# Loading attention probabilities after the next logits, in a convolution with attention on Trainium2

## The edit

The loads of the probabilities go from right behind the regroup to the end of the SP step. They are then those of unit t+2 instead of t+1, and wait for the logits of unit t+3. The logits of a unit wait on TensorE for the stored probabilities of the unit before it. The fourth part of the combine, and its evacuation by VectorE, move ahead of the logits and of the first half of the softmax.

```diff
--- before.py
+++ after.py
@@ -275,9 +275,13 @@
                 sp.dma_start(dst, tl[:, k]).then_inc(s_as, 16)
 
             def load_probs(t):
-
-                k = ring(t, 2)
-                wait(sp, s_as, lin(t, 16, 16))
+                k = ring(t, 2)
+                if isinstance(t, int) and t == NT - 1:
+                    wait(sp, s_as, 16 * NT)
+                    wait(sp, s_c, 4 * (t - 1))
+                else:
+
+                    wait(sp, s_l, lin(t, 1, 2))
                 for n in range(GT + 1):
                     lo, hi = max(0, 2 * n - 2), min(GR, 2 * n + 1)
                     at = ring(t, 3) * SCR + n * NA + (lo - (2 * n - 2)) * PF
@@ -304,12 +308,12 @@
             def step(t):
                 if present(t + 1):
                     move_v(sp, t + 1, 0, NG // 2)
-                if present(t + 1):
-                    load_probs(t + 1)
                 if present(t + 2):
                     store_probs(t + 2)
                 if present(t + 5) and not (isinstance(t, int) and t + 5 < 2):
                     load_x(t + 5)
+                if present(t + 2):
+                    load_probs(t + 2)
 
             run(sp, step)
 
@@ -445,6 +449,7 @@
                 k = ring(t, 2)
                 wait(pe, s_pu, lin(t, 1, 1))
                 wait(pe, s_sm, lin(t, SM, 1 - SM))
+                wait(pe, s_as, lin(t, 16))
                 for n in range(2):
                     for a in range(2):
                         last = nc.tensor.matmul(psl[:, n, 0:NA // 2], pooled[:, k, a],
@@ -506,10 +511,9 @@
                     v_group(t + 2, 1)
                 if here:
                     combine(t, 2)
+                    combine(t, 3)
                 if present(t + 3):
                     logits(t + 3)
-                if here:
-                    combine(t, 3)
                 if ahead:
                     v_group(t + 2, 2)
                 if present(t + -1):
@@ -738,10 +742,9 @@
                     res_add(t + -1, 0)
                 if here:
                     y_out(t, 2)
+                    y_out(t, 3)
                 if present(t + 3):
                     softmax_in(t + 3)
-                if here:
-                    y_out(t, 3)
                 if behind:
                     res_add(t + -1, 1)
                 if present(t + 3):
```

## The program it belongs to

```python
# x: (B, H, W, C); K = 3, S = 2, heads = 8, kk = 9, hd = 32, h = w = 128
xn = group_norm(x, G=32)
a = mean_pool_2x2(xn).reshape(B, h * w, C) @ attn_w.T + attn_b
a = softmax(a.reshape(B, h * w, heads, kk, kk).transpose(0, 2, 1, 3, 4) * hd ** -0.5)
cols = unfold(xn, K, pad=1, stride=S)            # 9 taps of every window
v = einsum('blpi,poi->blpo', cols, conv_w.reshape(kk, C, C))
o = einsum('bnlpq,bnlqd->bnlpd', a, v)           # "combine"
y = fold(o, (H, W), K, pad=1, stride=S) @ proj_w.T + proj_b
return x + y
```

## Where the time went without the edit

| what | value |
|---|---|
| time, median of 3 runs | 5069.82 us |
| the profiled execution's own time, its span | 5096.31 us, 5094.5 us |
| granted TensorE clock, mean | 0.996 |
| PE busy | 4476.4 us (88%) |
| DVE busy | 3567.5 us (70%) |
| POOL, ACT busy | 2187.8 us (43%), 1570.7 us (31%) |
| shares of the chain that ended last | PE 59%, SP queue 21%, DMA 10% |
| of these, SP queue issuing loads of probabilities, the regroup | 11%, 10% |
| PE waiting at the combine for loads of probabilities | 83.9 us in 108 waits |
| SP queue waiting with the regroup for v | 613.0 us in 253 waits |

### Its profile

One profiled execution on the slowest core, in us unless ns is written; L12 is line 12 of the kernel. 1 busy time (PEld: TensorE's weight loads), 2 busy tenths in 40 slices (PEclk: granted clock), 3 DMA queues, 4 the chain that ended last, 5 costly groups with the idle time before them and its releaser, 6 DMA issues.

```text
span 5094.5 us, 150314 instructions
## 1 busy us (share of the span) xinstructions
PE 4476.4 (88%) x56848; PEld 3590.9 (70%) x56848; DVE 3567.5 (70%) x6996; ACT 1570.7 (31%) x3334; POOL 2187.8 (43%) x1807
## 2 busy tenths in 40 slices
PE   0003999999999999999999999999999999999998
PEld 0002777777777777777777777777777777777776
DVE  7887666666666766666766767667667666776774
ACT  0001333333333333333333333333333333333332
POOL 0002444444444444444444544444444444444443
PEclk9999999999999999999999999999999999999999
DMA  9784777787778877777778877778778777877785
GB/s 360 308 351 161 224 224 226 226 229 228 226 221 228 230 223 221 228 219 228 228 226 230 232 225 226 227 224 229 223 218 229 223 230 228 231 229 225 225 228 166
DMA packets 1000694, 1179.74 MB, mean 232 GB/s; under 512 B 416580, under 2 KB 863944, under 8 KB 995784
## 3 DMA queue, kind: packets, MB, share of 16 engines
q1 hardware_dynamic: 715400, 607.59, 39.8%
q0 software_dynamic: 110656, 402.70, 24.3%
q10 hardware_dynamic: 174080, 160.50, 13.8%
HBM read 627.02 MB, written 220.18 MB: 166 GB/s over the span
## 4 chain that ended last, share of the span: by engine, by line
PE 59%; SPq 21%; DMA 10%; issue 5%; DVE 4%; ACT 1%; DVEq 0%; POOL 0%; ACTq 0%
PE psv L424 23%; PE psc L466 15%; PE psp L477 12%; SPq L286 11%; SPq L231 10%; PE psl L450 8%; DMA agvg<-scr_probs 6%; DMA agvg<-in_x 4%; DVE res L616 2%; ACT vtok L567 1%; PE psx L486 1%; DVE slab L616 1%; DVE slab L623 1%; DVE agvg L652 0%; DVEq L616 0%
## 5 line engine op out<-in xcount | busy, mean ns | idle before, releaser
L466 PE MATMUL psc<-agvg 126*32 126x78 f32 x40960 | 1204.0, 251 | 122.9 <-DMA agvg<-scr_probs 83.9
L466 PEld LDWEIGHTS psc<-agvg 126*32 126x32 f32 x40960 | 962.3, 112 | 416.5 <-issue 375.4
L367 POOL TENSOR_TENSOR res<-res,pb 128x1024 f32<-128x1024 f32 (+1 forms) x256 | 640.4, 2502 | 1331.7 <-DVE res L725 1315.8
L424 PE MATMUL psv<-wvh,xl 128*128 128x256 f32 (+1 forms) x3072 | 1189.9, 387 | 7.9 <-ACT vtok L561 5.6
L424 PE MATMUL psv<-wvl,xh 128*128 128x256 f32 (+1 forms) x3072 | 1038.9, 338 | 18.1 <-issue 18.1
L424 PE MATMUL psv<-wvh,xh 128*128 128x256 f32 (+1 forms) x3072 | 1037.1, 338 | 0.0
L477 PE MATMUL psp<-wp,y 128*128 128x256 f32 x4096 | 996.7, 386 | 2.1 <-DVE res L725 2.1
L565 ACT ACTIVATE vtok<-psv,vscale 128x256 f32<-128x256 f32 x768 | 363.8, 474 | 1692.1 <-PE psv L424 1692.1
L477 PEld LDWEIGHTS psp<-wp,y 128*128 128x128 f32 x4096 | 757.9, 190 | 148.6 <-issue 45.0
L561 ACT ACTIVATE vtok<-psv,vscale 128x256 f32<-128x256 f32 x768 | 338.8, 475 | 1325.6 <-issue 1083.0
L424 PEld LDWEIGHTS psv<-wvh,xl 128*128 128x128 f32 x3072 | 579.5, 189 | 152.3 <-issue 87.2
(11 more groups left out here) (70 smaller groups left out, 3973.8 us busy)
## 6 DMA issues: line engine op xcount, KB each, us to landing
agvg<-in_x SPq DMA_DIRECT2D x32, 4096.0 KB, 12.7
slab<-in_x POOLq DMA_DIRECT2D x256, 512.0 KB, 5.6
xraw<-in_x SPq DMA_DIRECT2D x512, 256.0 KB
res<-in_x POOLq DMA_DIRECT2D x254, 512.0 KB, 7.1
out_y<-res POOLq DMA_DIRECT2D x254, 512.0 KB
agvg<-vtok ACTq DMA_DIRECT2D x1024, 126.0 KB
agvg<-vtok SPq DMA_DIRECT2D x1024, 126.0 KB
scr_probs<-tl SPq DMA_DIRECT2D x256, 324.0 KB, 3.4
```

Of the source, the lines that this page charges most:

```text
L367: nc.gpsimd.tensor_tensor(tile, tile, pb[:].unsqueeze(1).unsqueeze(1).broadcast_to([P, 2, n, C]), ALU.add).then_inc(s_rb, 1)
L424: last = nc.tensor.matmul(psv[:, bank, at * C:(at + n) * C], x_part[:, k, 2 * a + row, first:first + P], w_part[:, a, ki, kj].rearrange("p ...
L466: last = nc.tensor.matmul(psc[part, s % 2, n // 4, 3 * GR * (g - g0):3 * GR * (g - g0 + 1)], vg[0:KP, k, g, n * HD:(n + 1) * HD], probs[:, n],
```

## Timing with the edit

New time over old: 1.3293, so slower.

The changed kernel takes 6752.47 us (median of 4 runs, 6741.28 to 6755.56) against 5074.48 us for the kernel before (median of 4 runs, 5066.87 to 5097.08): the means have a ratio of 1.3293, with a 95% interval of 1.3247 to 1.3339. It is slower by a third, and far above the range that was forecast. The profiled execution took 6741.28 us, with a span of 6739.7 us.

A forecast was written before the change was run, and what follows sets the result against it. Bound by 256 units of 17.9 us each; with the change 17.4 us of TensorE work plus 1.8 us standstill make 19.2 us, 1.3 us more a unit or 330 us in all, giving 5400 us, range 5210 to 5560 us.

The forecast's parts named there:

- the side: Whole kernel: predicted slower, chance 0.83, against 0.13 for faster and 0.04 for within 0.3%.
- the mechanism: TensorE ahead of each unit's logits: stands still 1.8 us for the stored probabilities, whose store queues behind the regroup.
- what the change was to win: First combine of each unit: its wait for loaded probabilities should go, 0.5 us a unit, at most 130 us.
- the landing of the store: Store behind the regroup: lands 3.4 us after issue plus about 0.5 us, 10.9 us into the unit.
- the moments of the issue and of the logits: Within a unit: regroup occupies the queue to 7.0 us, store goes next, logits are due at about 9.1 us.
- the clock: Logits after TensorE's stop: the prediction gave no clock effect and added no time for slower matmuls.
- the forecast's 17.4 us: TensorE's work alone in one unit, taken from two undisturbed logits following each other, without the added wait.
- The rival that the forecast named: SP queue: regroup leaves faster, store lands within 2 us, logits don't wait; about 4940 us; chance of faster 0.13.

## Review

### Why the prediction was wrong

The main cause of the measured outcome: TensorE, whose program is in order, waits ahead of the logits of every unit for the store of the previous unit's probabilities, 5.3 us on average, and then runs these logits at little more than half the clock, for 1.8 us more. The store stands in the SP queue right behind the regroup of v, which itself can only start when TensorE has made that v at the end of its step before. Letting the SP queue wait in TensorE's place, with all else as changed, brought the kernel from 6752.5 to 5077.7 us, 0.9986 of the kernel before. Keeping the wait but issuing the store ahead of the regroup brought it to 5018.8 us.

The rows on which the following rests: logits and combine of the kernel before; then the store of the changed kernel (its issues, ns min/median/max; from issue to landing).

```profile
L450 PE MATMUL psl<-wa,pooled 128*128 128x324 f32 x2048 | 628.0, 450 | 0.0
...
L466 PE MATMUL psc<-agvg 126*32 126x78 f32 x40960 | 1204.0, 251 | 122.9 <-DMA agvg<-scr_probs 83.9
```

```profile
L275 SPq DMA_DIRECT2D scr_probs<-tl x256: 338/1470/2917, 468.3 to 6686.0; - x128
...
DMA to landing us min/median/max: 2.9/6.7/9.9
```

- **Right: the side, and the mechanism.** The forecast said that the wait for the stored probabilities would stop TensorE in every unit because the store is queued behind the regroup. The waits show just that, 255 times.
- **Right, and small: what the change was to win.** The forecast put the removed wait of the combine for loaded probabilities at 130 us at most. With the change, the idle time of PE ahead of the combine falls from 122.9 to 26.6 us, and the loads, about 5.2 us of issues for 14 DMAs where 4.6 us were forecast, are done before the next regroup is due.
- **Wrong: the landing of the store.** This is the step that failed. The forecast took the 3.4 us that the store needed before, added 0.5 us for its new place, and got a wait of 1.8 us in a unit. It measured 6.7 us, and the wait 5.3 us. The 3.4 us belonged to another moment: there the store was issued some 7 us after the end of the regroup's issues, behind 14 small loads in the SP queue. Now it follows directly behind ten DMAs of 126 KB or a little less, five of them in its own queue, and in one of the waits the DMA engines were 99% busy at 316 GB/s. With the wait taken off TensorE, the store in the same place still took 5.5 us; with the fourth combine moved but loads and store left where they were, 3.4 us. So the place behind the regroup makes the store late. The Trainium skill, "DMA: Bandwidth & Descriptors", "Queues, rings and completion order", says that the descriptors of a queue are consumed on each engine in ring order, which agrees with it. The DMA packets in the traces show what the store met (medians over the units). Before the change its first packet moved 0.9 us after the start of its issue, behind 318 small packets of the loads (288 bytes or less); after it, 2.6 us, behind 157 packets of 1 KB of the regroup in its own queue, while 143 of ScalarE's queue and 89 of GpSimd's moved as well. From its first to its last packet it took 1.9 us before and 3.5 us after, after with another 107 and 75 packets of those two queues among them; before, there were none. How much of this is the queue's own order and how much the load of all queues on the engines was not told apart.
- **Nearly right: the moments of the issue and of the logits.** The forecast let the regroup start 1.0 us into the unit, take 6.07 us, and TensorE reach the logits at 9.1 us. In the median over the units of the changed kernel it starts at 0.97 us and takes 6.2 us, as long as before (6.2 us), the store's issue follows 0.1 us later, and the combine ends at 8.8 us. So the measured wait is made up of the forecast's 1.8 us, 6.7 - 3.9 = 2.8 us more for the landing, and about 0.6 us for these moments.
- **Missing: the clock.** The forecast reckoned the stop as lost time alone, and put the slower matmuls behind it at nothing. After 5.0 us without work TensorE ran the logits at a granted clock of 0.59, in 4.14 us instead of 2.38. Over the launch, the logits' busy time rose from 628.0 to 1095.7 us, by 468 us or 1.8 us a unit. That this follows from the standstill was shown by filling it: with the fourth part of the combine computed six times over, the kernel did more work and became 249 us faster than the changed kernel, at 507 instead of 711 ns a matmul of the logits. No wait ahead of the logits existed before from which this could have been read, and 88% of busy time at a clock of 0.996 hid the question.

One standstill of 5.1 us does stand in the trace before, ahead of a combine near its end, at 5063.6 us, and the 4.0 us behind it have a granted clock of 0.59: the price of a standstill could have been read there.

By the unit, the forecast's 17.4 us with the wait and the slower logits as measured are 17.4 + 5.3 + 1.8 = 24.5 us; the stores of the changed kernel are issued 24.4 us apart ((6686.0 - 468.3) / 255).

Over the launch the sum closes to within 70 us: 1344.7 us of waiting and 468 us of slower logits are 1813 us; less 96 us that the combine no longer waits, 1716 us. The spans differ by 6739.7 - 5094.5 = 1645 us, so some 70 us more came back elsewhere on TensorE, of which 51 us are the combine's busy time.

The rival that the forecast named, a regroup that leaves the queue faster and a store that lands within 2 us of its issue, is far off: the regroup took as long as before, and the fastest of the 256 stores took 2.9 us.

### What to carry to other kernels

A wait that is moved onto an in-order engine has to be priced by when its releaser lands in its new place, not by the time from issue to landing that it had elsewhere: read what stands ahead of it in its queue, and whether the head of that queue waits for the same engine. If so, the engine, the queue and the landing form a loop, and here each turn of it was one unit. The cheap remedies here were to issue the small, urgent DMA ahead of the large ones (5018.8 us), or to let the queue wait instead of the busy engine (5077.7 us, no faster than the kernel before).

### What the runs showed of the hardware that was not expected

- A DMA of 324 KB took a median of 3.4 us from issue to landing behind 14 small loads, and 6.7 us directly behind five large DMAs of the same queue (9.9 us at worst). The issuing instruction itself was held longer as well: a median of 1.47 us instead of 0.36 us. The first packet moved 2.6 us after the start of the issue instead of 0.9 us, behind 157 packets of 1 KB of the earlier DMAs of the same queue.
- Behind 254 of 255 standstills of 3.2 to 12.3 us the logits took 3.5 us or more instead of 2.45; in the unit shown the clock was 0.59 for about 4 us. The length of the one wait doesn't decide it: with most of the standstill filled, a wait of 1.24 us left the clock at 1.00 and one of 2.00 us was followed by 0.70, while in the changed kernel one of 3.6 us left it at 1.00. Work of no other use, put into the standstill, made the kernel faster.
